# A vision-transformer block on one core: each engine with its own work order before the feed-forward part, and the second normalisation reduced to its mean there

## The chip, the core and the metric

One core of a Trainium2 chip runs the whole kernel in one launch. Its engines are TensorE (PE, matrix products into PSUM), VectorE (DVE), ScalarE (ACT), GpSimd (POOL) and SyncE (SP, which here only issues transfers). Each works through its own list of instructions in order, and they meet only at semaphores. The metric is the device time of one execution in microseconds.

## The reference

The image `x` (4 images, 128x128) is cut into 8x8 patches: 1024 tokens of 64 pixels. Each token gets 512 features, the mean squared distance to 512 blocks. Then comes one transformer layer: attention that is linear in the tokens, without a softmax, and a feed-forward part with weights reduced to their signs.

```
h   = (sq_a - 2*cross + sq_b) / 64                         # [1024, 512], cross = patches @ blocks.T
qkv = layernorm(h) @ w_qkv.T;  q, k = relu(q), relu(k)     # 16 heads of 32
vk  = [v; 1] @ k.T  per image and head                     # 33 x 32
out = vk @ q;  out = out[:-1] / (out[-1:] + 1e-15)
h   = h + out @ w_proj.T + b_proj
n   = layernorm(h)                                         # (h - mean) / sqrt(var + 1e-5)
hid = relu((n @ sign(w_up).T) * up_scale)                  # 2048 wide
h   = h + (hid @ sign(w_down).T) * down_scale * output_scale
```

## The kernel before

**Precision.** Products that need fp32 accuracy run on a rounded type (fp32r) in parts: a tensor is split into a high half (a rounded copy, made by ScalarE) and a low half (the difference, made by VectorE or GpSimd), and three products (or two, with weights that are exact signs) are added up in PSUM. So every result that TensorE leaves in PSUM is read twice before TensorE can use it again: once for the high half, once for the low half. Where GpSimd makes the low half (it cannot read PSUM), ScalarE makes a full copy in SBUF first (`kq_full`, `t_copy`).

**Units of work.** The 1024 tokens are 8 tiles of 128. The list of work up to the feed-forward part consists of units:
- `kq i` (L866 to L873): one bank of k (i = 0 to 3 and 8 to 11, a tile of tokens each) or of q (128 channels for 512 tokens); two matmuls of 512 columns. The first normalisation is folded in, because h is a linear function of the patch.
- `M 1`, `M 2` (L798): the combined weights of q (its duplicated rows) and of v.
- `G i`: k against the features `xa` for image i (L886, six matmuls); `VK i`: the head-wise product with v (L902, twelve of 132 columns).
- `out i`: vk times q for tile i (L925); VectorE divides and writes `att` (L696 to L702).
- `aT i` and `xT i`: four transposes of `att` or of the normalised tile `x2` (L945).
- `proj i`: the output projection (L960, twelve matmuls); VectorE adds it, the token's squared sum and h, and takes the statistics (L718 to L722).
- `ln i`: the second normalisation. ScalarE takes the root (L502), VectorE a reciprocal and a Newton step in four instructions of one column (L729 to L732) and writes `x2 = (h - mean) * rs2` (L738).
- `early up`: the first half (256 tokens) of the first two steps of the feed-forward part.

**Order.** One list, `order`, gives the units to ScalarE, VectorE and GpSimd. TensorE has `pe_order`, which is `order` up to the projection of tile 1 and then a different sequence. Every engine passes through its list in this order, so a step that waits holds up all that stands behind it on that engine. The banks of PSUM go by fixed rules (`kq_bank`, `bank_of`, `out_banks`, `vk_banks`, `proj_bank`).

GpSimd adds the bias of the projection to `h_sb` (tiles 0 to 3 before its list, 4 and 5 behind `kq 15`, 6 and 7 behind `VK 2`), and splits the projection's weights into `wp_hi` and `wp_lo` (L350, L352) as soon as `xa` is ready for the first four tiles. VectorE builds `xa` in three instructions (L623 to L626), for tiles 0 to 3 behind `kq 3` and for tiles 4 to 7 ahead of `kq 6`. GpSimd makes the low halves of `kq 8` to `kq 15` (L361), with a second copy by ScalarE (L464) for each.

**Feed-forward part.** 512 tokens (a chunk) are worked through in 16 steps of 128 hidden units: `up` (L825, 8 matmuls), ReLU and scale by ScalarE (L437), the split by VectorE (L636, L638), and `down` (L840, 8 matmuls) into four banks that add up over the 16 steps. Tiles 4 to 7 go through `out`, `aT`, `proj`, `ln` and `xT` between the first steps of chunk 0 (the list `side`). At the end of a chunk VectorE multiplies the sums by the scale `ds_b` (L648) and GpSimd or VectorE adds h. SP issues the loads of the "up" weights when the third combined weight is done, and those of the "down" weights after `VK 3` and all low halves of k and q; `ds_b` comes behind them.

Of the kernel before, what the change touches and what calls it, by code (L numbers as in the profile page):

```python
# [5 lines left out]
P = 128  # L6
# [4 lines left out]
C = 512  # L11
# [18 lines left out]
def vit_tower(nc, uf_t, uf_tok, blocks, blocks_t, w_qkv, w_proj, b_proj, w_up, w_down, up_scale, down_scale,  # L30
# [12 lines left out]
    with ExitStack() as ctx:  # L43
# [8 lines left out]
        def sem(name):  # L52
# [47 lines left out]
        sd2, y2, t2, rs2 = (sb(n, [P, TT]) for n in ("sd2", "y2", "t2", "rs2"))  # L100
# [27 lines left out]
        mv1_done, sd1_done, xa_done = sem("mv1_done"), sem("sd1_done"), sem("xa_done")  # L128
# [11 lines left out]
        proj_done, h2_done, mv2_done, sd2_done, rs2_done, x2_done = (  # L140
            sem("proj_done"), sem("h2_done"), sem("mv2_done"), sem("sd2_done"), sem("rs2_done"), sem("x2_done"))
# [12 lines left out]
        order = [("kq", u) for u in range(4)] + [("M", 1), ("M", 2), ("kq", 4), ("kq", 5), ("G", 0), ("kq", 6), ("kq", 7),  # L154
                                                 ("G", 1), ("kq", 8), ("kq", 9), ("VK", 0), ("kq", 10), ("kq", 11), ("VK", 1)]
        order += [("kq", 12), ("out", 0), ("kq", 13), ("G", 2), ("out", 1), ("aT", 0), ("kq", 14),
                  ("kq", 15), ("G", 3), ("aT", 1), ("out", 2), ("VK", 2), ("out", 3), ("aT", 2), ("proj", 0),
                  ("ln", 0), ("proj", 1)]

        pe_order = order + [("aT", 3), ("proj", 2), ("xT", 0), ("out", 4), ("xT", 1), ("proj", 3), ("xT", 2),  # L160
                            ("VK", 3), ("out", 5), ("early up", 0), ("xT", 3), ("early up", 1), ("aT", 4)]
        order += [("ln", 1), ("aT", 3), ("xT", 0), ("proj", 2), ("ln", 2), ("xT", 1), ("proj", 3), ("xT", 2), ("VK", 3),
                  ("ln", 3), ("out", 4), ("xT", 3), ("out", 5), ("aT", 4)]
        shared = [key for key in order if key[0] in ("G", "aT", "xT")]
# [16 lines left out]
        def bank_of(kind, i):

            if (kind, i) in shared:
                return 4 + shared.index((kind, i)) % 2
            return 6 if kind == "aT" else 7

        def bank_read(key):

            if key[0] == "G":
                return gl_done, key[1] + 1  # L190
            return (tc_done, by_pool.index(key) + 1) if key in by_pool else low_half(key)
# [19 lines left out]
        def out_banks(i):  # L211

            return 2 if i == TPC else 2 * (i % 2) if i < TPC else 6

        def vk_banks(i):
            return 6 if i < B - 1 else 0

        def proj_bank(i):
            return 6 + i % 2 if i < TPC else 7

        def two_banks(first):

            return ps[:, first:first + 2, 0:2 * G1].rearrange("p a (g c) -> p a g c", g=2)
# [18 lines left out]
        def _(sp):  # L242
# [24 lines left out]
            sp.wait_ge(kq_plo, 8)  # L267
# [15 lines left out]
        def _(pool):  # L283
# [64 lines left out]
            pool.wait_ge(ld_wp, 16)  # L348
            pool.wait_ge(xa_done, 1)
            nc.gpsimd.tensor_scalar(wp_hi[:], wp_raw[:], 1.0, 0.0, ALU.mult, ALU.add).then_inc(wph_done, 1)  # L350
            pool.wait_ge(wph_done, 1)
            nc.gpsimd.tensor_tensor(wp_lo[:], wp_raw[:], wp_hi[:].bitcast(f32), ALU.subtract).then_inc(wpl_done, 1)  # L352

            for kind, i in order:
                if kind == "kq" and i >= 8:
                    pool.wait_ge(kq_copy, i - 7)
                    if is_k(i):
                        dst, hi = k_lo[:, k_tile(i) % 4, :], k_hi[:, k_tile(i) % 4, :]
                    else:
                        dst, hi = q1_lo[:, i % 4, :], q1_hi[:, i % 4, :]  # L360
                    nc.gpsimd.tensor_tensor(dst, kq_full[:, i % 2, :], hi.bitcast(f32), ALU.subtract).then_inc(kq_plo, 1)  # L361
                if kind == "VK" and i >= 2:
# [4 lines left out]
                if (kind, i) in by_pool:  # L367
# [17 lines left out]
        def _(act):  # L385
# [54 lines left out]
            for kind, i in order:  # L440
                if kind == "M" and i == 1:
# [7 lines left out]
                elif kind == "kq":  # L449
# [8 lines left out]
                    nc.scalar.activation(dst, ps[:, kq_bank[i], :], ACT.Relu).then_inc(kq_hi, 1)  # L458
                    if i >= 8:
                        if i == 8:  # L460
                            act.wait_ge(xa_done, 2)
                        if i >= 10:
                            act.wait_ge(kq_plo, i - 9)
                        nc.scalar.activation(kq_full[:, i % 2, :], ps[:, kq_bank[i], :], ACT.Relu).then_inc(kq_copy, 1)  # L464
                elif kind == "G":
                    act.wait_ge(g_done, i + 1)
                    if i >= 2:
                        act.wait_ge(vk_done, i - 1)
                    nc.scalar.activation(g_hi[0:XW, i % 2, :], ps[0:XW, bank_of("G", i), :],
                                         ACT.Copy).then_inc(gh_done, 1)  # L470
# [5 lines left out]
                elif kind in ("aT", "xT"):  # L476
                    n = turns[(kind, i)]
                    act.wait_ge(t_done, n + 1)
                    src = ps[:, bank_of(kind, i), :].rearrange("p (g c) -> p g c", g=CT)
                    if kind == "aT" and i >= 2:  # L480
                        act.wait_ge(proj_done, i - 1)
                    nc.scalar.activation(transposed(kind, i, 0), src, ACT.Copy).then_inc(th_done, 1)
                    if (kind, i) in by_pool:
# [62 lines left out]
        def _(dve):  # L546
# [57 lines left out]
            def scales():  # L604
# [10 lines left out]
                nc.vector.tensor_scalar(es1[:], es1[:], ATT_EPS, None, ALU.mult)  # L615
# [24 lines left out]
            def scale_sums(chunk, i):  # L640
# [409 lines left out]
```

## Time and profile before

| | |
|---|---|
| time, median of 3 runs | 218.64 us (218.41 to 219.82) |
| profiled execution | 219.1 us; its span from first to last instruction 217.3 us |
| mean granted TensorE clock | 0.969 |
| busy share of the span | PE 94%, PEld 76%, DVE 56%, ACT 46%, POOL 26% |
| chain that ended last | PE 74%, DVE 17%, DMA 3%, issue 2%, ACT 2% |
| of it, by line | L825 27%, L840 25%, L960 7%, L925 4%, L945 3%, L886 3%, L902 3% |
| transfers | 16.14 MB, mean 74 GB/s |

The profile comes from one execution. Busy time counts an engine as busy from an instruction's start to its end, and matmuls overlap each other, so a busy TensorE is not a TensorE at its peak: at half the granted clock it is as busy, and does half the work. The granted clock stands beside each stretch as a share of 2.4 GHz. An instruction's own duration can hold a wait that no semaphore shows.

### The profile page before, as it was taken

Reading aid. Unit: us, or ns where it says so; the run is one execution under the profiler, and the core shown is the slowest. Engines: PE = TensorE matmul, PEld = TensorE weight load, DVE = VectorE, ACT = ScalarE, POOL = GpSimd, SP = SyncE. Lnnn points to the kernel's source line nnn. Section 1 sums busy time; section 2 is a strip of 40 time slices with the busy share of each in tenths; the row PEclk is TensorE's granted clock in tenths of the full one; section 3 lists DMA queues with packets and bytes.
Section 4 is the critical chain, followed back from the end, with each engine's and each line's share of the span. In section 5 each row is a group of like instructions: output and inputs, shape, how many; then the busy total and the mean of one; then the engine's idle time right before and its main releaser. Section 6 shows DMA issues by size and latency. Waiting matters only on the chain.

```text
span 217.3 us, 2825 instructions
## 1 busy us (share of the span) xinstructions
PE 203.6 (94%) x954; PEld 164.9 (76%) x954; DVE 121.4 (56%) x244; ACT 100.0 (46%) x184; POOL 57.4 (26%) x67
## 2 busy tenths in 40 slices
PE   7999794999998789999999999999999999999990
PEld 7466373988886788878888788888888888888870
DVE  6698988346578877527556355323464333333365
ACT  5376745535335334543624534535353535353520
POOL 7287195627827400020020200000161000000021
PEclk9999998569999969999999999999999999999999
DMA  5992397000000498000000000000022000000005
GB/s 153 346 386 81 101 397 278 0 2 5 0 0 0 138 362 323 0 0 2 3 0 0 0 3 0 0 0 0 0 100 97 2 0 0 0 0 0 0 0 193
DMA packets 8955, 16.14 MB, mean 74 GB/s; under 512 B 1264, under 2 KB 1264, under 8 KB 8944
## 3 DMA queue, kind: packets, MB, share of 16 engines
q1 hardware_dynamic: 8944, 16.00, 20.8%
q8 instruction: 6, 0.10, 0.2%
q14 instruction: 5, 0.04, 0.1%
HBM read 13.90 MB, written 2.10 MB: 74 GB/s over the span
## 4 chain that ended last, share of the span: by engine, by line
PE 74%; DVE 17%; DMA 3%; issue 2%; ACT 2%; SPq 1%; ACTq 0%
PE ps L825 27%; PE ps L840 25%; PE ps L960 7%; PE ps L925 4%; PE ps L945 3%; DMA uf_raw<-uf_t 3%; PE ps L886 3%; PE ps L902 3%; DVE st L598 2%; DVE xa L623 2%; DVE t L731 1%; DVE k_lo L670 1%; DVE u L579 1%; DVE h_sb L771 1%; DVE rs L732 1%
## 5 line engine op out<-in xcount | busy, mean ns | idle before, releaser
L825 PE MATMUL ps<-x2t_hi,up_sgn 128*128 128x512 f32 (+1 forms) x136 | 52.4, 388 | 0.0
L825 PE MATMUL ps<-x2t_lo,up_sgn 128*128 128x512 f32 (+1 forms) x136 | 51.7, 383 | 0.0
L840 PE MATMUL ps<-dn_sgn,hid_hi 128*128 128x512 f32 x120 | 47.1, 392 | 0.0
L840 PE MATMUL ps<-dn_sgn,hid_lo 128*128 128x512 f32 x120 | 46.7, 389 | 0.0
L636 DVE CAST hid_hi<-hid 128x512 fp32r<-128x512 f32 x31 | 13.9, 448 | 56.1 <-ACT hid L437 56.0
L437 ACT ACTIVATE hid<-ps,us 128x512 f32<-128x512 f32 x32 | 22.0, 688 | 50.1 <-PE ps L825 50.1
L825 PEld LDWEIGHTS ps<-x2t_lo,up_sgn 128*128 128x128 f32 x136 | 26.4, 194 | 4.5
L825 PEld LDWEIGHTS ps<-x2t_hi,up_sgn 128*128 128x128 f32 x136 | 26.4, 194 | 4.5
L382 POOL TENSOR_TENSOR h_sb<-scaled,h_sb 128x512 f32<-128x512 f32 x6 | 7.8, 1326 | 79.6 <-DVE scaled L648 79.6
L840 PEld LDWEIGHTS ps<-dn_sgn,hid_hi 128*128 128x128 f32 x120 | 22.5, 188 | 4.6
L840 PEld LDWEIGHTS ps<-dn_sgn,hid_lo 128*128 128x128 f32 x120 | 22.5, 188 | 4.6
L638 DVE TENSOR_TENSOR hid_lo<-hid,hid_hi 128x512 fp32r<-128x512 f32 x31 | 22.4, 724 | 1.1
L370 POOL TENSOR_TENSOR x2t_lo<-t_copy,x2t_hi 128x512 fp32r<-128x512 f32 x6 | 7.7, 1288 | 49.2 <-ACT t_copy L487 49.2
L430 ACT ACTIVATE up_sgn<-up_raw 128x512 fp32r<-128x512 f32 (+1 forms) x32 | 19.8, 623 | 0.0
L433 ACT ACTIVATE dn_sgn<-dn_raw 128x512 fp32r<-128x512 f32 (+1 forms) x31 | 19.3, 622 | 0.0
L960 PE MATMUL ps<-wp_hi,at_hi 128*128 128x512 f32 x32 | 13.0, 405 | 0.0
L502 ACT ACTIVATE sd<-mv,eps 128x1 f32<-128x1 f32 x8 | 2.4, 296 | 22.5 <-DVE mv L722 22.5
L960 PE MATMUL ps<-wp_hi,at_lo 128*128 128x512 f32 x32 | 12.5, 391 | 0.0
L960 PE MATMUL ps<-wp_lo,at_hi 128*128 128x512 f32 x32 | 12.5, 390 | 0.0
L718 DVE SCALAR_TENSOR_TENSOR h_sb<-ps,sqa,h_sb 128x512 f32<-128x512 f32 x8 | 6.0, 748 | 10.1 <-PE ps L960 10.1
L798 PE MATMUL ps<-w_sb,bc 128*128 128x512 f32 x24 | 11.2, 596 | 0.0
L345 POOL TENSOR_TENSOR h_sb<-h_sb,bp_b 128x512 f32<-128x512 f32 x8 | 10.0, 1280 | 0.1
(157 smaller groups left out, 343.8 us busy)
## 6 DMA issues: line engine op xcount, KB each, us to landing
up_raw<-w_up SPq DMA_DIRECT2D x4, 1024.0 KB, 9.3
w_sb<-w_qkv SPq DMA_DIRECT2D x6, 512.0 KB, 7.4
dn_raw<-w_down SPq DMA_DIRECT2D x2, 1024.0 KB, 7.3
out<-h_sb SPq DMA_DIRECT2D x8, 256.0 KB, 2.0
dn_raw<-w_down SPq DMA_DIRECT2D x1, 1536.0 KB, 12.3
wp_raw<-w_proj SPq DMA_DIRECT2D x1, 1024.0 KB, 11.4
dn_raw<-w_down SPq DMA_DIRECT2D x1, 512.0 KB, 3.4
uf_raw<-uf_t SPq DMA_DIRECT2D x1, 256.0 KB, 6.3
```

Of the source, the lines that this page charges most:

```text
L345: nc.gpsimd.tensor_tensor(h_sb[:, t, :], h_sb[:, t, :], bp_b[:], ALU.add).then_inc(h_bias, 1)
L382: nc.gpsimd.tensor_tensor(h_sb[:, t, :], sums_of(t), h_sb[:, t, :], ALU.add).then_inc(fin_done, 1)
L430: nc.scalar.activation(up_sgn[:, step % 2], up_raw[:, :, bass.ds(c * P, P)], ACT.Sign).then_inc(upsgn_done, 1)
L433: nc.scalar.activation(dn_sgn[:, step % 2], dn_raw[:, c, :], ACT.Sign).then_inc(dnsgn_done, 1)
L437: nc.scalar.activation(hid[:, step % 2, :], ps[:, step % 2, :], ACT.Relu, scale=us[:, bass.ds(c, 1)]).then_inc(relu_done, 1)
L636: nc.vector.tensor_copy(hi, hid[:, slot, :]).then_inc(hidh_done, 1)
L638: nc.vector.tensor_tensor(lo, hid[:, slot, :], hi.bitcast(f32), ALU.subtract).then_inc(hidl_done, 1)
L798: last = mm(ps[:, 4 + i, :], bc[:, t, :], w_sb[:, t, col:col + C], start=(t == 0), stop=(t == CT - 1))
L825: last = mm(ps[:, step % 2, tokens], up_sgn[:, step % 2, t, :], x2t[chunk][part][:, t, tokens], start=(part == 0 and t == 0), stop=(part = ...
L840: last = mm(ps[:, acc_bank[chunk][i], :], half[:, step % 2, i * P:(i + 1) * P], dn_sgn[:, step % 2, :], start=(begin and part == 0), stop= ...
L925: last = mm(o[:, g // 2, g % 2, :], qs[i // TPC][a][:, g, (i % TPC) * P:(i % TPC + 1) * P], vks[b][:, b_i % 2, g, :], start=(j == 0), stop ...
L960: last = mm(ps[:, proj_bank(i), :], ats[a][:, i % 2, g, :], wps[b][:, g, :], start=(g == 0 and j == 0), stop=(g == CT - 1 and j == 2))
```

## The change

Four things change together.

1. **An order for each engine.** `pe_order`, `act_order`, `dve_order` and `pool_order` are written out as separate lists. Units are split: the copy for GpSimd (`copy12` and on) is a step of its own, so are `dup1`, `vklo`, `xa`, `sign0`, `wp0` and each bias. The PSUM bank of each unit stands in a table `bank`, and what a unit must wait for before it takes a bank in a table `held`.
2. **Who makes which low half.** VectorE makes those of `kq 8` to `kq 11` from PSUM; GpSimd keeps `kq 12` to `kq 15`. Those of `xT 0` to `xT 2` go from GpSimd to VectorE.
3. **GpSimd's other work.** Bias 4 and 5 come first, ahead of `wp0`; `wp0` waits for both parts of `xa`; bias 6 and 7 come last.
4. **The second normalisation.** Ahead of the feed-forward part only the mean is taken off: the instruction that adds up `h_sb` also gives its sum over the row, one instruction makes the negative mean `nm2`, and ScalarE writes `x2 = h - mean`. The factor `rs2` commutes with the products by signs and, being positive, with the ReLU; so it is multiplied in at the end, together with `ds_b`. The variances are taken between steps of the feed-forward part (`var`), and one root and one Newton step serve all eight tiles (`rs`).

```diff
-        order = [("kq", u) for u in range(4)] + [("M", 1), ("M", 2), ("kq", 4), ("kq", 5), ("G", 0), ("kq", 6), ("kq", 7),
...
+        pe_order = steps("kq0 kq1 kq2 kq3 M2 kq4 kq5 kq6 G0 kq7 G1 kq8 kq9 VK0 kq10 kq11 VK1 kq12 kq13 kq14 G2 kq15 out0 "
+                         "G3 out1 VK2 out2 aT0 out3 aT1 proj0 aT2 VK3 proj1 aT3 proj2 xT0 out4 proj3 xT1 out5 xT2 aT4 "
+                         "xT3 early0 early1")
+        act_order = steps("kq0 kq1 dup1 kq2 kq3 kq4 M2 kq5 G0 G1 kq6 kq7 kq8 kq9 kq10 VK0 kq11 kq12 kq13 copy12 copy13 G2 "
+                          "kq14 VK1 kq15 copy14 copy15 G3 aT0 aT1 VK2 aT2 aT3 x0 x1 x2 xT0 sign0 VK3 xT1 x3 "
+                          "xT2 xT3 aT4")
+        dve_order = steps("kq0 xa0 kq1 kq2 kq3 M2 kq4 G0 xa1 G1 kq5 VK0 kq6 kq7 kq8 kq9 kq10 vklo0 kq11 VK1 G2 out0 vklo1 "
+                          "out1 VK2 aT0 G3 out2 aT1 out3 proj0 proj1 proj2 VK3 out4 xT0 proj3 xT1 xT2 xT3 "
+                          "aT4 out5")
+        pool_order = steps("bias4 bias5 wp0 kq12 kq13 kq14 vklo2 kq15 aT2 aT3 vklo3 bias6 bias7")
+        bank = {("kq", 4): (7,), ("kq", 5): (5,), ("kq", 6): (4,), ("G", 0): (0,), ("kq", 7): (3,), ("G", 1): (2,),
...
+        held = {"kq5": "M1", "G0": "kq0", "kq7": "kq3", "G1": "kq2", "kq8": "kq4", "kq9": "M2", "VK0": "G0 kq1",
+                "kq10": "G1", "kq11": "kq5", "VK1": "VK0", "kq12": "kq6", "kq13": "kq7", "kq14": "kq8", "G2": "kq9",
+                "kq15": "kq10", "out0": "kq13 kq12", "G3": "kq11", "out1": "VK1", "VK2": "G2 kq14", "out2": "out0",
+                "aT0": "kq15", "out3": "out1", "aT1": "VK2", "proj0": "aT0", "aT2": "out2", "VK3": "out2 G3",
+                "proj1": "VK2", "aT3": "aT2", "proj2": "out3", "xT0": "out3", "out4": "aT1 proj1", "proj3": "aT3",
+                "xT1": "VK3", "out5": "out4", "xT2": "VK3", "aT4": "proj3", "xT3": "xT1", "early0": "proj2",
+                "early1": "xT0"}
         side = [[]]
         for i in range(TPC, TT):
-            side += [[("proj", i)], [("out", i + 1)] * (TPC < i < TT - 1) + [("ln", i)], [], [("aT", i + 1)] * (i + 1 < TT),
-                     [("xT", i)]]
+            side += [[("proj", i)], [("out", i + 1)] * (TPC < i < TT - 1) + [("x", i)], [("var", i)],
+                     [("aT", i + 1)] * (i + 1 < TT), [("xT", i), ("var", i - TPC)]]
...
-        by_pool = [("aT", 2), ("aT", 3)] + [("xT", i) for i in (0, 1, 2, 4, 5, 6)]
+        by_pool = [("aT", 2), ("aT", 3), ("xT", 4), ("xT", 5), ("xT", 6)]
...
             sp.wait_ge(vk_done, B)
-            sp.wait_ge(kq_plo, 8)
+            sp.wait_ge(kq_plo, 4)
...
-            pool.wait_ge(xa_done, 1)
+                    pool.wait_ge(xa_done, 2)
...
+                elif kind == "x":
+                    act.wait_ge(nm_done, i + 1)
...
+                    nc.scalar.activation(x2[:, i % 2, :], h_sb[:, i, :], ACT.Identity,
+                                         bias=nm2[:, i:i + 1]).then_inc(x2_done, 1)
...
-                nc.vector.tensor_tensor(sums_of(t), ps[:, acc_bank[chunk][i], :], ds_b[:],
-                                        ALU.mult).then_inc(mul_done, 1)
+                nc.vector.scalar_tensor_tensor(sums_of(t), ps[:, acc_bank[chunk][i], :], rs2[:, t:t + 1], ds_b[:],
+                                               op0=ALU.mult, op1=ALU.mult).then_inc(mul_done, 1)
...
-                                                   op0=ALU.add, op1=ALU.add).then_inc(h2_done, 1)
+                                                   op0=ALU.add, op1=ALU.add, accum_out=hs2[:, i:i + 1]).then_inc(h2_done, 1)
                     dve.wait_ge(h2_done, i + 1)
+                    nc.vector.tensor_scalar(nm2[:, i:i + 1], hs2[:, i:i + 1], -1.0 / C, None, ALU.mult).then_inc(nm_done, 1)
+                elif kind == "var":
                     chain(nc.vector.bn_stats(st2[:, i, :], h_sb[:, i, :]))
                     nc.vector.bn_aggr(mv2[:, i, :], st2[:, i, :]).then_inc(mv2_done, 1)
```

## Rows read from the trace of the kernel before

**Rows 1.** Windows: us; busy us (count) of PE, PEld, DVE, ACT, POOL; clock; DMA
```profile
24.00:34.90 10.90, 7.25 (x36) 5.54 (x36) 10.15 (x14) 4.93 (x11) 6.51 (x2) 1.00 0.90 330
34.90:46.70 11.80, 11.21 (x41) 9.22 (x41) 5.23 (x11) 6.45 (x14) 7.57 (x6) 0.57 0.15 53
46.70:70.60 23.90, 23.02 (x141) 19.58 (x141) 17.16 (x42) 10.61 (x22) 14.16 (x11) 1.00 0.00 1
70.60:76.78 6.18, 4.27 (x37) 4.12 (x37) 5.47 (x10) 1.85 (x4) 2.54 (x2) 1.00 0.51 162
76.78:82.30 5.52, 5.52 (x33) 5.51 (x34) 3.78 (x10) 2.67 (x5) 0.00 (x0) 0.69 0.95 348
82.30:208.00 125.70, 125.70 (x579) 103.82 (x578) 54.85 (x111) 58.86 (x106) 9.84 (x8) 1.00 0.06 21
```

**Rows 2.** Waits of TensorE, 18 to 90 us: total us, times, longest
```profile
PE ps L945 <- DVE x L738: 2.8, 2, 1.8
PE ps L866 <- DVE q_lo L670: 2.5, 1, 2.5
PE ps L886 <- DVE xa_lo L626: 1.1, 1, 1.1
PE ps L902 <- DVE vk L682: 0.5, 1, 0.5
```

**Rows 3.** Timeline of VectorE: start, us, engine, line, operation, idle before
```profile
22.51 2.48 DVE L670 SCALAR_TENSOR_TENSOR k_lo<-ps,k_hi 128x512 fp32r<-128x512 f32 x4
...
25.75 0.57 DVE L626 TENSOR_TENSOR xa_lo<-xa,xa_hi 128x392 fp32r<-128x392 f32 x1
...
37.47 0.71 DVE L687 TENSOR_TENSOR vk_lo<-vk,vk_hi 128x528 fp32r<-128x528 f32 x1 [0.71 <-ACT vk_hi L475]
...
43.65 0.76 DVE L702 TENSOR_TENSOR att<-ps,rden 128x256 f32<-128x256 f32 x2
...
58.65 0.75 DVE L718 SCALAR_TENSOR_TENSOR h_sb<-ps,sqa,h_sb 128x512 f32<-128x512 f32 x1 [1.88 <-PE ps L960]
...
61.60 0.55 DVE L738 TENSOR_SCALAR x<-h_sb,mv,rs 128x512 f32<-128x512 f32 x1
...
158.66 1.05 DVE L636 CAST hid_hi<-hid 128x512 fp32r<-128x512 f32 x1 [1.27 <-ACT hid L437]
```

**Rows 4.** Two lines of VectorE: ns min/median/max, first and last start
```profile
L623 DVE TENSOR_TENSOR xa<-uft,rr x2: 415/2218/4022, 24.9 to 29.3; 128x256 f32<-128x256 f32 x2
...
L636 DVE CAST hid_hi<-hid x31: 426/427/1048, 82.1 to 205.8; 128x512 fp32r<-128x512 f32 x31
```

**Rows 5.** Timeline of GpSimd, 26 to 157 us
```profile
26.48 1.92 POOL L350 TENSOR_SCALAR wp_hi<-wp_raw 128x2048 fp32r<-128x2048 f32 x1 [6.01 <-DVE xa_lo L626]
28.48 4.59 POOL L352 TENSOR_TENSOR wp_lo<-wp_raw,wp_hi 128x2048 fp32r<-128x2048 f32 x1
...
156.87 2.55 POOL L382 TENSOR_TENSOR h_sb<-scaled,h_sb 128x512 f32<-128x512 f32 x2 [31.40 <-DVE scaled L648]
```

**Rows 6.** Timeline of TensorE, 20 to 82 us
```profile
20.34 3.60 PE L798 MATMUL ps<-w_sb,bc 128*128 128x512 f32 x8
...
61.18 0.60 PE L945 MATMUL ps<-ident,att 128*128 128x128 f32 x4
61.53 0.48 PE L960 MATMUL ps<-wp_hi,at_hi 128*128 128x512 f32 x1
...
82.09 0.40 PE L960 MATMUL ps<-wp_hi,at_hi 128*128 128x512 f32 x1
```

**Rows 7.** Chain that ended last: start, us, engine, output, line, count
```profile
26.46 1.61 PE ps L886 x6
...
54.08 1.34 PE ps L925 x12
...
55.88 2.75 PE ps L960 x12
```

**Rows 8.** Timeline of ScalarE at 28.6 us
```profile
28.59 1.08 ACT L458 ACTIVATE q_hi<-ps 128x512 fp32r<-128x512 f32 x2
```

More of the change, by code:

```diff
@@ L160, in vit_tower, with steps @@
[L160 to L164, printed above, removed]
+        def steps(text):
+            return [(word.rstrip("0123456789"), int(word.lstrip("abcdefghijklmnopqrstuvwxyzABCDEFGHIJKLMNOPQRSTUVWXYZ")))
+                    for word in text.split()]
@@ L166, in vit_tower @@
+        for i in range(4):
+            bank["kq", i] = (i,)
+        for i in range(TPC, TT):
+            bank["out", i + (i == TPC)], bank["proj", i], bank["xT", i] = (6, 7), (7,), (7,)
+            bank["aT", i + (i == TPC)] = (6,)
+        held = {"kq5": "M1", "G0": "kq0", "kq7": "kq3", "G1": "kq2", "kq8": "kq4", "kq9": "M2", "VK0": "G0 kq1",
[6 rows of a table added]
         side = [[]]
         for i in range(TPC, TT):
-            side += [[("proj", i)], [("out", i + 1)] * (TPC < i < TT - 1) + [("ln", i)], [], [("aT", i + 1)] * (i + 1 < TT),
-                     [("xT", i)]]
+            side += [[("proj", i)], [("out", i + 1)] * (TPC < i < TT - 1) + [("x", i)], [("var", i)],
+                     [("aT", i + 1)] * (i + 1 < TT), [("xT", i), ("var", i - TPC)]]
@@ L179, in vit_tower @@
-        h_bank = [0, 1, 2, 7]
[L181 to L191, printed above, removed]
+        for step, more in zip(ffn, side + [[("rs", 0)]]):
+            for mine in (pe_order, act_order, dve_order, pool_order):
+                mine += [step] + more
@@ L193, in low_half, with turn, read_out @@
+        def turn(mine, key):
+            return [k for k in mine if k[0] in ("aT", "xT")].index(key)
+        by_pool = [("aT", 2), ("aT", 3), ("xT", 4), ("xT", 5), ("xT", 6)]
+        by_vector = [key for key in dve_order if key[0] in ("aT", "xT") and key not in by_pool]
+        h_bank = [0, 1, 2, 7]
         def low_half(key):
             return (tp_done, by_pool.index(key) + 1) if key in by_pool else (tl_done, by_vector.index(key) + 1)
+        def read_out(key):
+            kind, i = key
+            if kind in ("aT", "xT"):
+                return (tc_done, by_pool.index(key) + 1) if key in by_pool else low_half(key)
+            return {"kq": (kq_lo, i + 1) if i < 12 else (kq_copy, i - 11), "M": (m_dup, 4) if i == 1 else (vl_done, 1),
+                    "G": (gl_done, i + 1), "VK": (vk_full, i + 1), "out": (att_done, 2 * (i + 1)),
+                    "proj": (h2_done, i + 1)}[kind]
@@ L209, in k_tile, with two_banks, one_bank @@
             return u if u < 4 else u - 4
[L211 to L223, printed above, removed]
+        def two_banks(key):
+            a, b = bank[key]
+            return ps[:, a:b + 1, 0:2 * G1].rearrange("p a (g c) -> p a g c", g=2)
+        def one_bank(key):
+            return ps[:, bank[key][0], :]
         def transposed(kind, i, part):
@@ L347, in _ @@
             add_bias(range(TPC))
-            pool.wait_ge(ld_wp, 16)
-            pool.wait_ge(xa_done, 1)
[L350 to L362, printed above, removed]
+            for kind, i in pool_order:
+                if kind == "bias":
+                    if i == TPC:
+                        pool.wait_ge(es_done, 1)
+                    add_bias([i])
+                elif kind == "wp":
+                    pool.wait_ge(ld_wp, 16)
+                    pool.wait_ge(xa_done, 2)
+                    nc.gpsimd.tensor_scalar(wp_hi[:], wp_raw[:], 1.0, 0.0, ALU.mult, ALU.add).then_inc(wph_done, 1)
+                    pool.wait_ge(wph_done, 1)
+                    nc.gpsimd.tensor_tensor(wp_lo[:], wp_raw[:], wp_hi[:].bitcast(f32), ALU.subtract).then_inc(wpl_done, 1)
+                elif kind == "kq":
+                    pool.wait_ge(kq_copy, i - 11)
+                    nc.gpsimd.tensor_tensor(q1_lo[:, i % 4, :], kq_full[:, i % 2, :], q1_hi[:, i % 4, :].bitcast(f32),
+                                            ALU.subtract).then_inc(kq_plo, 1)
+                elif kind == "vklo":
                     pool.wait_ge(vkh_done, i + 1)
@@ L438, in relu @@
                                      scale=us[:, bass.ds(c, 1)]).then_inc(relu_done, 1)
-            for kind, i in order:
-                if kind == "M" and i == 1:
+            for kind, i in act_order:
+                if kind == "dup":
                     duplicates(ma, mb, slice(C, 2 * C), 5, 2, m_lo, m_dup)
@@ L847, in _ @@
             for kind, i in pe_order:
+                for key in steps(held.get(f"{kind}{i}", "")):
+                    pe.wait_ge(*read_out(key))
                 if kind == "M":
-                    if i == 2:
-                        centred(2)
+                    centred(2)
                 elif kind == "kq":
@@ L970, in _ @@
                         up(i, 0, i + 1)
[L971 to L972 removed]
+                elif kind == "early":
                     pe.wait_ge(*low_half(("xT", 1)))
```

224 lines of the change are left out of this document (89 added, 135 removed), and 3 rows, old and new, of the table bank.

## Prediction

> **What bounds the kernel now.** I read the windows first, for TensorE's busy time and granted clock by stretch. From 82.3 us to 208.0 us TensorE is busy in every microsecond at a granted clock of 1.00: the feed-forward part is bound by its matmuls, and the change touches none of them. Before 82.3 us it is not: the clock is 0.57 from 34.9 to 46.7 us and 0.69 from 76.8 to 82.3 us, and 1.00 in the stretches between [rows 1]. The waits of TensorE come next: it stood still 2.5 us for q_lo, 1.1 us for xa_lo, 0.5 us for vk and twice, 2.8 us together, for x, the normalised tile [rows 2]. Then the rows of the engines that it waited for.
>
> The stall for q_lo is not VectorE's own work. VectorE formed xa for the second four tiles in 4.02 us; the same instruction for the first four took 0.42 us. GpSimd held wp_lo from 28.48 to 33.07 us, and the long xa, begun at 29.3, ended 0.3 us after that; so an instruction of VectorE that reads two tensors from SBUF waits until GpSimd's running instruction is over. A cast from SBUF to SBUF, 0.43 us as a rule, took 1.05 us at 158.66 us beside GpSimd's pair from 156.87 to 159.42 us, and ended 0.29 us after it, so casts wait likewise [rows 3, 4, 5]. The stalls for x come from the chain behind each projection: h_sb, statistics, a root on ScalarE, four one-column instructions and x on VectorE, from 58.65 to 62.15 us undisturbed (3.5 us), longer where GpSimd is in the way [rows 3].
>
> So what can be won lies between the first k tiles, 18 us, and the projection of tile 4, whose first matmul stands at 82.09 us [rows 6].
>
> **Prices.** A matmul of 512 columns costs 0.229 us at full clock (2.75 us for 12), so one "kq" unit 0.46 us, one "G" 1.37 us, one "proj" 2.75 us, and a half-width "up" of 8 matmuls about 0.92 us, an estimate by columns. An "out" or "VK" is 1.34 us, four transposes 0.35 us to the next group [rows 6, 7]. On VectorE one k_lo has a pitch of 0.6 us (four in 2.48 us), three steps of xa 1.4 us, vk_lo 0.71 us, and one "out" unit 1.3 us, of which the last two instructions are 0.76 us (its two small ones I take as 0.25 us each) [rows 3]. ScalarE's copies have a pitch of 0.5 us (two in 1.08 us) [rows 8]. GpSimd needs 6.6 us for both halves of w_proj and, by a quarter of wp_lo, 1.15 to 1.3 us for one 128x512 tile [rows 5].
>
> **The walk.** I lay each engine's new list out with these prices; an instruction starts when its engine, its data and its bank are free.
>
> *To G0.* Nothing changes up to M2, which ends at 23.94 us [rows 6]. kq4, kq5 and kq6 follow to 25.3 us (kq4's wait for ScalarE's duplicates now ends in time, since they come after two k tiles and not four). G0 wants xa for tiles 0 to 3. VectorE reaches it after one k_lo, at 23.1 us, but here the change adds a collision: the bias additions of tiles 4 and 5 now run on GpSimd from about 21.9 us, each 1.2 us and more. Whichever gets in first, first xa instruction, second bias and cast queue up behind each other: xa is done at 25.7 us, k_lo of kq1 at 26.3 us, G0 starts at 26.45 us. So TensorE idles 1.15 us, as before (1.1). Without any lock G0 would start at 25.4 us; that end, 1.05 us better, I keep for the range.
>
> *To VK1.* kq7, G1, kq8, kq9 follow without a wait to 30.55 us (VectorE: kq2, kq3, v_lo, kq4, g_lo at 29.5). VK0 to 31.9. xa for tiles 4 to 7 now runs 29.45 to 30.85 us, and the w_proj halves wait for it on GpSimd: the 4.02 us become 1.4 and the 2.5 us stall goes. g_lo of G1 is there at 31.5, before kq10 starts at 31.9. kq11 to 32.8, VK1 33.0 to 34.35. It started at 36.8 us before, after the last 0.5 us wait.
>
> *To out0.* kq12, kq13, kq14, G2, kq15: VectorE's low halves (kq6 33.4, kq7 34.0, kq8 34.65, kq9 35.3, kq10 35.9) are each ahead of the unit that wants the bank; kq15 ends at 37.55 us. Here what is late next shows: GpSimd has w_proj from 30.9 to 37.5 us, VectorE's vk_lo of image 0, ready to start at 36 us, reads two tensors from SBUF and waits; it ends at 38.25 us. Queued behind it are kq11, VK1 and g_lo of G2. out0 starts at 38.4 us: 0.85 us of idle.
>
> *To proj0.* out0 39.7, G3 41.1, out1 42.45, VK2 43.8. vk_lo of image 1 waits once behind GpSimd's q_lo of kq14 (41.2 to 42.5) and is done at 43.1, in time for out2 at 43.8. out2 45.15, aT0 45.5, out3 46.85, aT1 47.2; the low half of aT0 is done by 46.85; proj0 starts at about 47.25 us and ends at 50.0 us.
>
> *To the feed-forward.* aT2 50.4, VK3 51.7, proj1 54.5, aT3 54.85, proj2 57.6, xT0 57.95, out4 59.3, proj3 62.05, xT1 62.4, out5 63.75, xT2 64.1, aT4 64.45, xT3 64.8, two early ups 66.65, their second halves 68.5. Each release comes first: aT2's low half from GpSimd at 52.8; x0 at 56.5; x1 at 57; x2 at 59.3, after nm2 at 58.6; x3 at 63.75, after ScalarE's other work; xT3's low half 66.2; att of out5 at 68.15, the tightest, 0.35 us ahead of proj4. Little of this has slack, but nothing stops TensorE.
>
> proj4 starts at 68.5 us in place of 82.09 us: **13.6 us**. As a check: the waits of 6.9 us [rows 2] less the 2.0 us that stay make 4.9 us; the clock's part is (1 - 0.57) x 11.8 = 5.1 us and (1 - 0.69) x 5.5 = 1.7 us [rows 1]; together 11.7 us. The walk has 1.9 us more, because it goes by bare pitches: a group's first matmul after transposes comes some 0.1 us dearer than the next ones, and every hand-over has a latency. I take the middle of the two, **12.7 us**.
>
> **Small parts.** A tile's centring moves from VectorE (0.55 us) to ScalarE. The trace has no Identity from SBUF with a pointer; the nearest rows are a copy from PSUM, 0.5 us of pitch, and VectorE's 0.75 us for h_sb [rows 3, 8]; I take 0.65 us. The sum of h_sb in the instruction that writes it is not shown: nothing, to 0.75 us, a whole second pass of it [rows 3]; I take 0.2 us, a one-column instruction, plus the same for nm2. At the top end, four times 0.75 us on VectorE after proj0 would push out5 past proj4 by up to 3 us, less the 3 us that VectorE idles there: 1 us into the range. Eight statistics move into the feed-forward part, 0.9 us each; VectorE is busy there 55 of 126 us, ScalarE 59 [rows 1], so they and the one late root cost nothing; if that cover were gone, 1 us. On SP's queue the loads of the "down" weights wait for VK3, which moves ahead of three projections, to 51.7 us, and the first is wanted at 65 us, in a stretch with next to no other transfers (0.00 of the DMA engines' time from 46.7 to 70.6 us) [rows 1]: nothing. The down scale's load stays behind them. The final product becomes a two-scalar form, 0.75 in place of 0.7 us [rows 3]: 0.1 to 0.2 us at the very end, where VectorE's chain sets the end.
>
> Sum: 12.7 - 0.2 = 12.5 us, from the span 217.3 us to 204.8 us. The profiled execution took 219.1 us, so 206.6 us; the median of the runs stands 0.46 us under it: **206.1 us**.
>
> **The clock.** Two idles of 1.15 and 0.85 us remain. In the rows, the clock stood at 1.00 after the 1.1 us wait for xa_lo and from 70.6 us, after the first wait for x (1.0 us), and fell after the 2.5 us one and after the 1.8 us one [rows 1, 2]. By the Trainium skill, "TensorE: Matmul & The Clock Gate", "A second HAM failure mode: psum-queue depth-cycling", frequent small idles between groups of matmuls can also bring the throttle in; by that rule this tightly interlocked order would still lose one slow stretch, about 5 us, and come to 211.2 us. The trace bears it out only for the long waits.
>
> **Rivals.**
> 1. *The clock falls again*, after out0's wait or G0's: 11.8 us at 0.57 costs 5.1 us [rows 1]. Against it: the shorter idles above. For it: the wait at out0 hangs on wp_lo, and with 1 us more it is as long as the shorter of the two that lowered the clock. 211.2 us, chance 0.16.
> 2. *VectorE's queue becomes the bound* from 36 to 50 us. It is in order, and each two-input instruction that meets GpSimd costs up to 1.3 us, with everything behind it late. Three such (both vk_lo and one more) where the walk has no slack: 3.9 us, 210.0 us, chance 0.14.
> 3. *The change doesn't take effect on the path*: the feed-forward part starts no sooner, for instance because its weights' transfers collide with something. Against it: those transfers have the DMA engines nearly to themselves [rows 1]. 218 us, chance 0.02.
> 4. *Slower*: TensorE stays at half clock from out0 on and doesn't recover under the finer waits. The place is 38.4 to 68.5 us, 30 us of matmuls; the price 30 us, so 236 us; it decides the sign from about 25 us of half clock on. The longest such stretch in the trace is 11.8 us. Chance 0.03.
>
> **How the numbers follow.** My forecast has 0.65, 204.2 us (less 1.9 us: both remaining idles gone, or the bare walk with one of them) to 208.0 us (1.9 us on the other side: dearer sums, 1 us, and longer hand-overs). With rivals 1 and 2 the range goes to 211.2 us; what is left out is less than 0.2. Faster by over 1%, about what can be told from no change, holds in the forecast and rivals 1 and 2: 0.95. Within 1%: 0.02. Slower: 0.03.
>
> **What would show it.** In the changed trace: VK1 at 33 us, out0 at 38.4, proj0 near 47, proj4 near 68.5 us; second xa instruction near 0.4 us; a vk_lo that ends just after wp_lo; clock 1.00 from 26 us on; the feed-forward stretch again 126 us long without idle. Wrong would be a clock under 0.9 in 30 to 68 us, TensorE idle over 1.5 us in one place, or a feed-forward stretch that grew.

## The result, and the profile after

The changed kernel takes 210.18 us (median of 4 runs, 209.76 to 210.62) against 218.63 us: a ratio of 0.959, 95% interval 0.955 to 0.963. It is faster by 8.5 us. The forecast was 206.1 us, from 204.2 to 211.2: 4 us above the figure. It lies inside the range only by luck: the forecast itself ended at 208.0 us, the rest of the range was held open for rivals 1 and 2, and neither of them is what happened.

The profiled execution has a span of 208.7 us. I cut it at three matmuls that both kernels have: the start of M2, the first matmul of proj 4, and the first of the last weights' group.

| stretch | before | after | difference |
|---|---|---|---|
| start to M2 (same code) | 20.34 | 21.18 | +0.84 |
| M2 to proj 4 | 61.75 | 48.59 | -13.16 |
| proj 4 to the last group, at 208.91 and 200.23 | 126.82 | 130.46 | +3.64 |
| last group to the end | 8.39 | 8.47 | +0.08 |
| span | 217.3 | 208.7 | -8.6 |

The rows of TensorE for these marks and for its waits, in the changed kernel (start, us, engine, line, operation, idle before and its releaser); they answer to [rows 6, 7]:

```profile
21.18 3.60 PE L813 MATMUL ps<-w_sb,bc 128*128 128x512 f32 x8
...
27.04 0.45 PE L889 MATMUL ps<-k_hi,xa_hi 128*98 128x512 f32 x1 [0.64 <-DVE k_lo L694]
...
33.49 0.31 PE L900 MATMUL ps<-v_hi,g_hi 98*128 98x132 f32 x1
...
38.93 0.30 PE L918 MATMUL ps<-vk_hi,q_hi 128*128 128x132 f32 x1 [0.61 <-DVE vk_lo L711]
...
47.80 0.48 PE L948 MATMUL ps<-wp_hi,at_hi 128*128 128x512 f32 x1
...
69.77 0.40 PE L948 MATMUL ps<-wp_hi,at_hi 128*128 128x512 f32 x1
...
84.03 0.50 PE L948 MATMUL ps<-wp_hi,at_hi 128*128 128x512 f32 x1 [1.32 <-POOL x2t_lo L393]
...
200.23 0.47 PE L999 MATMUL ps<-up_sgn,at_hi 128*128 128x512 f32 x1
```

VK1 at 33.49, out0 at 38.93 and proj0 at 47.80 us stand 0.5 us behind the walk, in a profile whose M2 begins 0.84 us later. The waits of TensorE, beside [rows 2]:

```profile
PE ps L948 <- POOL x2t_lo L393: 3.3, 3, 1.3
PE ps L889 <- DVE k_lo L694: 0.6, 1, 0.6
PE ps L918 <- DVE vk_lo L711: 0.6, 1, 0.6
```

The 2.5 us for q_lo and the 2.8 us for x are gone, as is the wait for vk. Two of 0.6 us are left where the walk had them. New, and in no step of the prediction, are three before a projection, 3.3 us in all, for x2t_lo on GpSimd. The windows, beside [rows 1]:

```profile
24.80:34.90 10.10, 9.46 (x53) 7.51 (x53) 9.81 (x17) 7.21 (x14) 4.05 (x3) 1.00 0.90 324
34.90:46.70 11.80, 11.19 (x80) 9.73 (x79) 10.25 (x17) 6.11 (x12) 7.44 (x4) 1.00 0.22 81
46.70:62.00 15.30, 15.30 (x93) 13.33 (x93) 9.12 (x26) 7.22 (x14) 5.17 (x4) 1.00 0.54 191
62.00:69.77 7.77, 7.77 (x65) 7.56 (x64) 4.97 (x13) 4.56 (x9) 3.79 (x3) 1.00 0.58 203
69.77:115.00 45.23, 41.89 (x207) 34.13 (x206) 21.81 (x50) 20.94 (x37) 4.01 (x4) 1.00 0.00 1
115.00:199.90 84.90, 84.90 (x377) 70.30 (x378) 33.74 (x62) 40.11 (x70) 5.74 (x5) 1.00 0.03 13
```

The granted clock is 1.00 in all of them. From 69.77 to 115 us TensorE is busy 41.89 of 45.23 us: this stretch had no idle before.

VectorE and GpSimd, beside [rows 3, 4, 5] (two timelines; the second fence is GpSimd):

```profile
24.42 1.32 DVE L650 CAST xa_hi<-xa 128x392 fp32r<-128x392 f32 x1
...
29.91 0.42 DVE L648 TENSOR_TENSOR xa<-uft,rr 128x256 f32<-128x256 f32 x1
...
36.32 2.35 DVE L711 TENSOR_TENSOR vk_lo<-vk,vk_hi 128x528 fp32r<-128x528 f32 x1
...
51.21 0.74 DVE L740 SCALAR_TENSOR_TENSOR h_sb<-ps,sqa,h_sb 128x512 f32<-128x512 f32 x1
51.88 0.08 DVE L740 DVE_READ_ACCUMULATOR h_sb<-ps,sqa,h_sb 128x1 f32 x1
52.00 0.15 DVE L743 TENSOR_SCALAR nm<-hs 128x1 f32<-128x1 f32 x1
```

```profile
22.79 2.72 POOL L366 TENSOR_TENSOR h_sb<-h_sb,bp_b 128x512 f32<-128x512 f32 x2 [1.43 <-DVE es L640]
...
33.48 4.63 POOL L380 TENSOR_TENSOR wp_lo<-wp_raw,wp_hi 128x2048 fp32r<-128x2048 f32 x1
38.06 3.01 POOL L383 TENSOR_TENSOR q_lo<-kq_full,q_hi 128x512 fp32r<-128x512 f32 x2
...
82.71 1.26 POOL L393 TENSOR_TENSOR x2t_lo<-t_copy,x2t_hi 128x512 fp32r<-128x512 f32 x1 [16.53 <-ACT t_copy L505]
```

The second xa takes 0.42 us in place of 4.02. The cast of the first takes 1.32 in place of 0.36, as it meets the bias pair (22.79 to 25.51 us). vk_lo takes 2.35 us and ends at 38.67, behind wp_lo (to 38.11). The accumulated sum adds an instruction of its own, DVE_READ_ACCUMULATOR, of 0.08 us, and nm of 0.15 us. The x of ScalarE, beside [rows 8]:

```profile
59.53 0.72 ACT L522 ACTIVATE x<-h_sb,nm 128x512 f32<-128x512 f32 x1 [1.44 <-DVE nm L743]
```

And the last product at the end, on VectorE:

```profile
200.96 0.75 DVE L674 SCALAR_TENSOR_TENSOR scaled<-ps,rs,ds_b 128x512 f32<-128x512 f32 x1 [0.88 <-PE ps L999]
```

### The profile page after: what moved, and what is told of

It reads as the page before. It is cut to its first block, busy times and chain, and to the rows that moved or that the text cites. A ratio compares the mean times of both kernels' runs of the same rounds, so it can differ in the third digit from the quotient of the medians.

```text
span 208.7 us, 2788 instructions
## 1 busy us (share of the span) xinstructions
PE 196.5 (94%) x954; PEld 158.9 (76%) x954; DVE 114.0 (55%) x231; ACT 99.9 (48%) x178; POOL 49.1 (24%) x60
## 4 chain that ended last, share of the span: by engine, by line
PE 71%; DVE 12%; issue 8%; DMA 3%; POOL 2%; ACT 2%; SPq 1%; POOLq 0%
PE ps L840 25%; PE ps L855 23%; PE ps L948 10%; PE ps L918 4%; DMA uf_raw<-uf_t 3%; PE ps L936 3%; DVE st L623 2%; PE ps L889 2%; PE ps L900 2%; POOL x2t_lo L393 2%; DVE k_lo L694 1%; DVE vk_lo L711 1%; DVE u L604 1%; DVE h_sb L786 1%; PE ps L999 1%
## 5 line engine op out<-in xcount | busy, mean ns | idle before, releaser
L840 PE MATMUL ps<-x2t_hi,up_sgn 128*128 128x512 f32 (+1 forms) x136 | 51.1, 380 | 0.0
L840 PE MATMUL ps<-x2t_lo,up_sgn 128*128 128x512 f32 (+1 forms) x136 | 50.6, 377 | 0.0
L840 PEld LDWEIGHTS ps<-x2t_lo,up_sgn 128*128 128x128 f32 x136 | 25.6, 188 | 4.6
L840 PEld LDWEIGHTS ps<-x2t_hi,up_sgn 128*128 128x128 f32 x136 | 25.6, 188 | 4.5
L393 POOL TENSOR_TENSOR x2t_lo<-t_copy,x2t_hi 128x512 fp32r<-128x512 f32 x3 | 3.8, 1269 | 44.8 <-ACT t_copy L505 44.8
L948 PEld LDWEIGHTS ps<-wp_hi,at_hi 128*128 128x128 f32 x32 | 6.0, 188 | 5.6 <-POOL x2t_lo L393 4.6
```

The lines of the kernel that those rows point to most:

```text
L840: last = mm(ps[:, step % 2, tokens], up_sgn[:, step % 2, t, :], x2t[chunk][part][:, t, tokens], start=(part == 0 and t == 0), stop=(part = ...
L948: last = mm(one_bank((kind, i)), ats[a][:, i % 2, g, :], wps[b][:, g, :], start=(g == 0 and j == 0), stop=(g == CT - 1 and j == 2))
```

## The experiments

Each is an edit of the changed kernel, but for two, said to be of the kernel before. The marks in the text are those of the table above. The runs were made in two groups, each with the kernel before measured beside it: 218.65 us for the first (the waiting line undone, the normalisation alone, `wp_lo` back in front, the bias pair), 219.58 us for the second (the same line in the kernel before, `wp_lo` in pieces, the control, all three). "Ratio" is to the kernel before of the same group.

### One line of the feed-forward part undone

```diff
                     elif i > TPC:
-                        pe.wait_ge(*low_half(("xT", i - 1)))
+                        pe.wait_ge(*read_out(("xT", i - 1)))
```

> The changed kernel, in which the projections of tiles 5 to 7 again wait only until ScalarE has copied the transposed tile before them out of the bank, not until GpSimd has its low half. Theory: the three waits of TensorE for x2t_lo in the feed-forward part (3.3 us) and the dearer first matmul behind each (0.1 us) are all that this part has lost, and nothing else is late there: 206.6 to 207.0 us against 210.2, the stretch from proj 4 to the last down step 126.4 us as before the change. Rival: other work (VectorE's variances, ScalarE's x) is late there too and takes the place of the wait: 209 us or more, with a wait for h_sb, nm or x in its place.

Measured: 205.69 us (205.49 to 206.44), ratio to before 0.942 (0.938 to 0.945). From proj 4 to the last group 126.79 us, against 130.46 with the line and 126.82 before the change. The two waits of the order stay, and nothing takes the place of the three:

```profile
PE ps L889 <- DVE k_lo L694: 0.6, 1, 0.6
PE ps L918 <- DVE vk_lo L711: 0.6, 1, 0.6
```

So the 3.64 us are this line's. The median fell by more than the 3.7 us of this stretch: in its profile M2 began at 20.10 us, 1.08 us sooner, in code that both share. The theory gave 206.6 to 207.0 and was right in the mechanism, and 0.9 us too high.

### The same line, alone, in the kernel before

```diff
-                        pe.wait_ge(*bank_read(("xT", i - 1)))
+                        pe.wait_ge(*low_half(("xT", i - 1)))
```

> The kernel before with one line of the change alone: the projections of tiles 5 to 7 wait for GpSimd's low half of the transposed tile before them, not for the copy out of the bank. Theory (this line is what the feed-forward part lost): 3.7 us slower, 222.3 us, with three waits for x2t_lo. Rival (it only hurts with the new order of that part): within 1 us of 218.6.

Measured: 222.7 us (222.28 to 222.82) against 219.58 for the kernel before in the same group, ratio 1.016 (1.012 to 1.020). The stretch from proj 4 on is 130.50 us, 3.7 us longer. Waits of TensorE:

```profile
PE ps L960 <- POOL x2t_lo L370: 3.3, 3, 1.3
PE ps L866 <- DVE q_lo L670: 2.5, 1, 2.5
PE ps L945 <- DVE x L738: 1.4, 2, 0.9
```

The line costs the same under the old order. M2 to proj 4 takes 60.99 us, 0.76 less than in the profile before. The smaller waits for x are not the reason, since the second x comes as much ahead of the old trace (0.70 us, counted from M2) as the first: 0.71 us are won between G 2 and aT 0, where the slow stretch behind the wait for q_lo ends sooner (0.82 from 44 to 48 us, where the profile before has 0.66). But these waits show something else. The first row is the kernel before, the others are this run:

```profile
70.66 0.63 PE L945 MATMUL ps<-ident,x 128*128 128x128 f32 x4 [0.94 <-DVE x L738]
```

```profile
70.20 0.63 PE L945 MATMUL ps<-ident,x 128*128 128x128 f32 x4 [0.91 <-DVE x L738]
...
76.32 1.09 PE L945 MATMUL ps<-ident,x 128*128 128x128 f32 x4 [0.51 <-DVE x L738]
```

```profile
70.20:72.60 2.40, 2.40 (x22) 2.40 (x23) 1.83 (x4) 0.91 (x3) 0.00 (x0) 1.00 0.00 0
72.60:79.70 7.10, 6.59 (x33) 6.32 (x33) 6.15 (x15) 1.54 (x3) 2.54 (x2) 0.52 0.90 323
```

Here the granted clock falls behind the first wait for x, of 0.91 us, and before the second. In the profile before, after 0.94 us at the same unit, it stayed at 1.00 until behind the second wait [rows 1]. TensorE then takes longer over the same work, and so waits less for the second x.

The bank of the transposed tile is free once ScalarE has copied it; the low half that GpSimd makes from that copy takes 1.3 us more, and the projection needs only the bank.

### The new normalisation alone, in the kernel before

```diff
                     nc.vector.scalar_tensor_tensor(h_sb[:, i, :], ps[:, proj_bank(i), :], sqa[:, i:i + 1], h_sb[:, i, :],
-                                                   op0=ALU.add, op1=ALU.add).then_inc(h2_done, 1)
+                                                   op0=ALU.add, op1=ALU.add, accum_out=hs2[:, i:i + 1]).then_inc(h2_done, 1)
...
+                elif kind == "ln":
+                    act.wait_ge(nm_done, i + 1)
...
+                    nc.scalar.activation(x2[:, i % 2, :], h_sb[:, i, :], ACT.Identity,
+                                         bias=nm2[:, i:i + 1]).then_inc(x2_done, 1)
...
```

(An excerpt: the variances, the one root and the factor in the last product move as in the change.)

> The kernel before with the new normalisation alone: mean only ahead of the feed-forward part, x on ScalarE, variances between the steps, factor in the last product; order, banks and who makes which low half as before. Theory (two separate gains): the waits for x of 2.8 us and the slow stretch behind the second, 1.7 us, go, those around 35 us stay: 213.8 to 214.6 us against 218.6. Rival (the x waits stem from the order, with GpSimd in the way): another wait comes at 70 to 78 us, and 216.5 us or more.

Measured: 214.2 us (214.04 to 214.75), ratio 0.981 (0.978 to 0.984). M2 to proj 4 is 56.94 us, 4.81 us less than before. The waits for x are gone; those of the order stay (four waits, of which these are the largest), and so does the slow stretch behind the first. Waits and windows:

```profile
PE ps L869 <- DVE q_lo L680: 2.5, 1, 2.5
PE ps L889 <- DVE xa_lo L635: 1.1, 1, 1.1
```

```profile
34.50:46.50 12.00, 11.40 (x43) 9.35 (x44) 5.29 (x11) 6.68 (x14) 7.58 (x6) 0.57 0.15 55
46.50:76.90 30.40, 30.33 (x207) 27.17 (x207) 14.85 (x40) 16.44 (x31) 16.59 (x13) 1.00 0.17 57
```

So of the 13.16 us between M2 and proj 4, 4.8 are the normalisation's by itself and the other 8.4, by difference, came with the rest of the change (orders, banks, who makes the low halves), which no run has alone. The theory's 4.5 us (2.8 us of waits, 1.7 us of clock) holds.

### wp_lo back in front of the second xa

```diff
-                    pool.wait_ge(xa_done, 2)
+                    pool.wait_ge(xa_done, 1)
```

> The changed kernel with the split of the projection's weights on GpSimd released by the first part of xa again, as before. wp_lo then runs from about 28.3 to 32.9 us over the second xa on VectorE, which waits from 29.9 to 33 us, and kq10 on TensorE gets its bank some 2 us late; the later wait of 0.6 us for vk_lo goes. Theory (the lock, and a clock that falls after a wait of about 2 us): net idle +1.5 us and a slow stretch of some 5 us behind it, 215.5 to 217.5 us. Rival (the clock does not fall after 2 us): 211.5 to 212 us with the clock at 1.00. Rival (order of these two is of no weight): 210.2 us.

Measured: 214.3 us (213.09 to 214.65), ratio 0.978 (0.975 to 0.982). M2 to proj 4 is 53.26 us, 4.67 us more. VectorE, then TensorE, then the windows:

```profile
29.02 3.46 DVE L648 TENSOR_TENSOR xa<-uft,rr 128x256 f32<-128x256 f32 x1
...
38.20 0.69 DVE L711 TENSOR_TENSOR vk_lo<-vk,vk_hi 128x528 fp32r<-128x528 f32 x1
```

```profile
34.14 0.50 PE L875 MATMUL ps<-ma,u 128*128 128x512 f32 x1 [2.35 <-DVE g_lo L698]
```

```profile
32.00:36.00 4.00, 1.86 (x6) 1.32 (x7) 3.93 (x8) 1.26 (x4) 0.21 (x1) 0.85 1.05 389
36.00:40.00 4.00, 4.00 (x17) 3.61 (x17) 4.00 (x7) 1.13 (x3) 0.00 (x0) 0.50 0.21 76
40.00:44.00 4.00, 4.00 (x20) 3.15 (x19) 0.69 (x2) 2.78 (x6) 2.54 (x2) 0.79 0.00 0
44.00:48.00 4.00, 4.00 (x32) 3.62 (x32) 3.44 (x9) 2.48 (x5) 1.29 (x1) 1.00 0.01 2
```

xa waits 3 us for wp_lo, TensorE 2.35 us for g_lo behind it, and the granted clock falls to 0.50 and is back at 1.00 by 44 us. Idle explains 2.35 - 0.61 = 1.7 us (vk_lo takes 0.69 us now, and its wait is gone), the clock (0.15 + 0.50 + 0.21) x 4 = 3.4 us; from kq10 to kq15 TensorE needs 8.46 us for what takes 5.18 in the changed kernel, 3.3 us more. Together that is 5.0 us, less 0.3 us by which G0 comes sooner behind M2 in this profile. The rival without a clock (211.5 to 212) is out. My figure was 1.2 us too high at its near end: I took the slow stretch from the kernel before, 5.1 us, and here it cost two thirds of that. So one line on GpSimd's list, which decides whether one instruction collides, is worth 4.7 us in the new order. What makes up the other 3.7 of the 8.4 us no run takes apart.

### The bias pair out of the first cast's way

```diff
                     if i == TPC:
-                        pool.wait_ge(es_done, 1)
+                        pool.wait_ge(xa_done, 1)
```

> The changed kernel with bias 4 and 5 on GpSimd held until the first part of xa is done, so that they do not meet its cast. Theory: the cast takes 0.36 us again in place of 1.32, k_lo of kq1 comes 0.95 us sooner, and the 0.64 us wait of TensorE before G0 goes; but the time gained is passed on only as far as the later waits allow (w_proj's split starts sooner by the same amount, so it is passed on): 209.5 us. Rival: the bias additions, now later, meet another instruction of VectorE and G1 or VK0 waits in its place: 210.2 us.

Measured: 208.69 us (208.61 to 209.11), ratio 0.955 (0.953 to 0.958). M2 to proj 4 is 47.76 us, 0.83 less, and the wait before G0 is gone. The cast, and vk_lo:

```profile
23.41 0.36 DVE L650 CAST xa_hi<-xa 128x392 fp32r<-128x392 f32 x1
...
34.46 2.33 DVE L711 TENSOR_TENSOR vk_lo<-vk,vk_hi 128x528 fp32r<-128x528 f32 x1
```

The cast takes 0.36 us. What was won is passed on whole, since w_proj's split waits for the second xa and moves with it: vk_lo is as long as in the changed kernel, but 1.9 us sooner on the clock (of which 1.0 us is M2's). The rival is out. The median is 0.8 us below the theory's 209.5, as M2 begins 1.0 us sooner in this profile.

### wp_lo in four pieces

```diff
-                    nc.gpsimd.tensor_tensor(wp_lo[:], wp_raw[:], wp_hi[:].bitcast(f32), ALU.subtract).then_inc(wpl_done, 1)
+                    for g in range(CT):
+                        nc.gpsimd.tensor_tensor(wp_lo[:, g, :], wp_raw[:, g, :], wp_hi[:, g, :].bitcast(f32),
+                                                ALU.subtract).then_inc(wpl_done, 1)
...
-                        dve.wait_ge(wpl_done, 1)
+                        dve.wait_ge(wpl_done, CT)
...
-                        pe.wait_ge(wpl_done, 1)
+                        pe.wait_ge(wpl_done, CT)
```

> The changed kernel with wp_lo made by GpSimd in four instructions of 128x512 in place of one of 128x2048. Theory (a two-input instruction of VectorE waits for the instruction that GpSimd is in, not for GpSimd's queue): vk_lo of image 0, which took 2.35 us, gets in at the next border, within 1.2 us and not after the last; TensorE's 0.6 us wait before out0 goes: 209.5 us. Rival (GpSimd keeps what it has while its queue is full): vk_lo ends with the last piece again, and 210.2 us.

Measured: 208.71 us (208.39 to 210.7), ratio 0.954 (0.950 to 0.958); the changed kernel in the same group, below, 209.67. M2 to proj 4 is 47.79 us, 0.86 less than that kernel's 48.65. VectorE, then GpSimd:

```profile
35.87 1.52 DVE L713 TENSOR_TENSOR vk_lo<-vk,vk_hi 128x528 fp32r<-128x528 f32 x1
```

```profile
33.03 5.51 POOL L381 TENSOR_TENSOR wp_lo<-wp_raw,wp_hi 128x512 fp32r<-128x512 f32 x4
```

vk_lo starts at 35.87 us, inside GpSimd's third piece (35.53 to 36.84), and ends at 37.39, while GpSimd's four run to 38.54: it got in at the border between the third and the fourth. The wait before out0 is gone. The four together take 5.51 us in place of 4.63. The fourth takes 1.77 us where the others take 1.30, so some 0.5 of the 0.88 us is GpSimd's wait for VectorE in its turn; the rest goes with four instructions in place of one.

### The control

> The changed kernel once more, beside the other kernels of this group, as their control. Theory: 209.8 to 210.5 us, with the three waits for x2t_lo (3.3 us) and the two of 0.6 us in the trace; what the executions differ by lies ahead of the first k unit, where the load of the patches lands.

Measured: 209.67 us (209.35 to 210.08), ratio 0.956 (0.953 to 0.959). M2 at 20.67 us, M2 to proj 4 48.65 us, from there to the last group 130.49 us: 0.06 and 0.03 us from the first profile of the same kernel, while M2 itself differs by 0.51 us.

### All three together

> The changed kernel with three edits together: projections 5 to 7 wait only for the copy out of the bank, bias 4 and 5 wait for the first xa, wp_lo in four pieces. Theory (the three are independent and each wait of TensorE that the trace shows goes): 210.2 - 3.7 - 0.8 - 0.6 = 205.1 us, with no wait over 0.2 us between 20 us and the tail. Rival (they uncover one another): 205.7 us, as with the first alone.

Measured: 204.8 us (204.12 to 205.37) against 209.67 for the control and 219.58 for the kernel before in the same group; ratio to the latter 0.935 (0.932 to 0.938). This is the fastest version of the case. M2 to proj 4 46.88 us, from there to the last group 126.78 us. Windows:

```profile
20.00:60.00 40.00, 40.00 (x234) 32.76 (x233) 30.48 (x71) 24.04 (x45) 19.97 (x16) 1.00 0.53 185
60.00:68.00 8.00, 8.00 (x66) 7.74 (x65) 5.67 (x13) 5.16 (x10) 3.48 (x3) 1.00 0.47 166
68.00:113.00 45.00, 45.00 (x221) 37.07 (x220) 21.84 (x52) 20.00 (x36) 4.55 (x4) 1.00 0.00 1
113.00:193.00 80.00, 80.00 (x357) 66.24 (x356) 32.32 (x58) 40.06 (x70) 5.27 (x4) 1.00 0.04 14
```

TensorE is busy in all of the 173 us from 20 to 193 us, at a clock of 1.00. The edits add up: 0.83 + 0.86 = 1.69 us expected before proj 4, 1.71 to 1.77 found, and 3.7 behind it. The theory's 205.1 us was 0.3 too high.

## Why the prediction was off by 4 us, point by point

- **The sum.** The span came to 208.7 us where I had 204.8. Of the 3.9 us between, 3.6 are the stretch from proj 4 on and 0.8 the head; the stretch from M2 to proj 4 gave back 0.5, the tail 0.1.
- **What bounds the kernel.** Right: the time came from before proj 4, from idle and from the clock. Wrong in the half-sentence "the change touches none of them": the change touches the waits of the projections inside the feed-forward part.
- **The step that failed** is the feed-forward part as a whole ("the feed-forward stretch again 126 us long without idle"). I priced what was moved into it (statistics, x, the root), found cover for it, and that held: with the one line undone the stretch is 126.79 us with all of that work in it. But I didn't price the one wait that was exchanged there. It was in the diff; its cost could be read before: a low half of GpSimd takes 1.3 us from the copy on, and between the transposes and the projection TensorE's list has only one step of eight matmuls. At proj 5 these end at 82.71 us, ScalarE's copy at 82.64, GpSimd's low half at 83.97. So the copy was covered and the low half was not: 1.32, 0.68 and 1.33 us of idle, and some 0.1 us for each first matmul behind it. This one term is 3.6 us.
- **The walk.** It said 13.6 us, the check by windows 11.7, and I took 12.7. The trace has 13.16, half a microsecond from the value taken. Marks: VK1 12.3 us behind M2 against 12.7 in the walk, out0 17.75 against 18.1, proj0 26.6 against 26.9, proj 4 48.6 against 48.2. So the walk had TensorE 0.4 us too late at VK1 and 0.4 us too early at proj 4. From proj 0 to proj 4 the trace takes 21.97 us for its 21.25: four projections of 2.80 to 2.85 us in place of 2.75, the half-width ups 3.91 us in place of 3.7, and transposes behind transposes 0.43 to 0.46 in place of 0.35.
- **The collision at G0.** Right in kind: the cast of the first xa waited for GpSimd, 1.32 us. The idle came to 0.64, not 1.15 us: G0 stood 5.86 us behind the start of M2 (6.1 in the walk), and kq6 ended 0.25 us later, its drain counted in. Undoing it gave 0.83 us; the bound I kept was 1.05.
- **The wait at out0.** Right: vk_lo behind wp_lo, 0.61 us for 0.85.
- **The clock.** Rival 1 (chance 0.16) didn't happen: after two waits of 0.6 us the clock is 1.00. With a wait of 2.35 us put back it fell, to 0.50 for some 4 us and half-way back in the next 4. Its price was 3.3 us there, not the 5.1 us that I had for it from the kernel before. But my reading that a wait of 1.0 us leaves the clock alone rested on one execution: with the waiting line in the kernel before, it fell behind a wait of 0.91 us. So the length of one wait doesn't settle it by itself, and what does is open. The profiles have nine waits of 0.6 us at G0 and out0 and no fall between one of them and the next wait; that is all that speaks for their being safe.
- **Rival 2** (VectorE's queue) is a wait of 0.6 us, not 3.9: the two vk_lo did take 2.35 and 1.74 us, 1.6 and 1.0 more than alone (I had said up to 1.3), and the work behind them had the slack but for that wait.
- **Small parts.** x on ScalarE 0.72 us (0.65 taken); the sum 0.08 + 0.15 us (0.2 + 0.2 taken); the tail 0.08 us (0.1 to 0.2). The weights for "down" were never late.
- **The head.** I compared spans as if the first 20 us were fixed. Unchanged code there put M2 at 20.0 to 21.2 us in the ten profiles. The chain has the transfer of the patches there, 6.31 us before and 7.16 us after. In all eight profiles whose chain holds this transfer M2 begins at 14.00 to 14.03 us plus the transfer's length, so the head's differences are the transfer's. Why the transfer varies is open.

## What to carry to other kernels

A new order written out by hand also rewrites the waits, and each has to be compared one by one with the one that it replaces: the release of a buffer and the readiness of the data made from it are two events, here 1.3 us apart, and a list that uses the later for the former gives away up to that difference each time (1.32, 0.68 and 1.33 us). Where two engines block each other inside instructions, cutting the long one into pieces bounds the harm, and holding it back until the other engine has passed removes it. Between any two profiles, cut at matmuls that both have before explaining a difference in the span.

## What the runs showed of the hardware

- The blocking goes both ways, and by instruction, not by queue. Beside vk_lo of image 0, GpSimd's next pair took 3.01 us where such a pair takes 2.55 [rows 5], and wp_lo in four pieces 5.51 in place of 4.63 us; VectorE got in behind a piece of 1.3 us. This is what the Trainium skill says in "SBUF — State Buffer", "SBUF: two separate sides": the pair of ports is an exclusive lock, held for the whole instruction by whichever engine takes it first. It counts VectorE's operations in a two-port mode among those that take the lock, and the cast's 1.32 us beside the bias pair agrees with that.
- The loss behind one wait isn't fixed, and a wait of under 1 us can bring it. 2.5 us of idle was followed by 11.8 us at 0.57 [rows 1, 2], a loss of 5.1 us; 2.35 us in another order by 0.85, 0.50 and 0.79 in 4 us each, 3.4 us. Of two waits for the same x in two executions of the old order, 0.94 us left the clock at 1.00 and 0.91 us was followed by 0.52 from 72.6 to 79.7 us.
- A sum taken by the instruction that writes a tile costs 0.08 us on VectorE as an instruction of its own; the main one takes 0.74 us against 0.75 before.
